# The first attention unit's loads and a bias column, moved across a stage boundary

### What does this kernel compute?

```python
x1 = _ln(x) * (1.0 + scale1) + shift1
qkv = (x1 @ qkv_w + qkv_b).reshape(Bc, Tc, 3, H, DH)
q, k, v = (qkv[:, :, 0], qkv[:, :, 1], qkv[:, :, 2])
attn = jnp.einsum('bthd,bshd->bhts', q, k) * scale
attn = jax.nn.softmax(attn, axis=-1)
attn_out = jnp.einsum('bhts,bshd->bthd', attn, v).reshape(Bc, Tc, INNER)
attn_out = attn_out @ out_w + out_b
x = x + gate1 * attn_out
```

### What does the change do?

The buffers of unit 0 are allocated before `finish_kv`; its queries and keys lie in the memory of `x1`, which nothing reads after `finish_kv` has made x2 from it. The SyncE stream of `finish_kv` loads unit 0 behind the store of the 17th tile of the last block, after it has waited for the stores of that block's first twelve tiles; 31 tiles are still to be stored. These loads stand in the same stream as the stores. Nothing in `finish_kv` waits for them. `attend2` starts with unit 1. TensorE makes the bias column before it waits for the last block's input, ahead of that block's 48 tiles. The semaphores of the loads are allocated earlier too.

```diff
+def load_unit(sp, g, u, what):
+
+    hg, bg = divmod(u, 4)
+    s = u % AHEAD
+    if what == "q":
+        sp.dma_start(g.q_raw[s].rearrange("p h n b t -> p (h n b t)"),
+                     g.q_dram[hg, bg].rearrange("d h n x -> d (h n x)")).then_inc(g.d_q[s], 16)
+    elif what == "k":
+        sp.dma_start(g.k2[s].rearrange("p h n b t -> p (h n b t)"),
+                     g.k_dram[hg, bg].rearrange("d h n x -> d (h n x)")).then_inc(g.d_k[s], 16)
+    else:
+        for n in range(4):
+            values = g.v_dram[n, bg].rearrange("(b t) c -> t b c", b=BB)
+            sp.dma_start(g.v2[s][TB * n:TB * n + TB, :, :], values[:, :, 512 * hg:512 * hg + 512]).then_inc(g.d_v[s], 16)
...
                 store_tile(sp, g, m, i, stage[:, v % RING, :]).then_inc(d_tile[v % RING], 16)
+                if v == LEFT + 16:
+                    for w in range(LEFT + 12 - RING, LEFT + 12):
+                        sp.wait_ge(d_tile[w % RING], 16 * (w // RING + 1))
+                    load_unit(sp, g, 0, "q")
+                    load_unit(sp, g, 0, "k")
+                    load_unit(sp, g, 0, "v")
...
-            pe.wait_ge(xl_ready, 2 * C)
-            for v in range(LEFT, len(todo)):
-                tile(v)
             pe.wait_ge(g.d_ow, 16)
             for c in range(C):
                 for h in range(H2):
                     last = M.matmul(bank[0][:, c:c + 1], g.ow_raw[:, h, P * c:P * c + P], g.vec[:, V_VB + h:V_VB + h + 1],
                                     start=(h == 0), stop=(h == H2 - 1))
             last.then_inc(bias_full, 1)
+            pe.wait_ge(xl_ready, 2 * C)
+            for v in range(LEFT, len(todo)):
+                tile(v)
...
-            for u in range(UNITS):
-                hg, bg = divmod(u, 4)
+            for u in range(1, UNITS):
...
+            first = g.x1[:, :, :, :].rearrange("p t c b -> p (t c b)").rearrange(
+                "p (s h n b t) -> p s h n b t", s=2, h=4, n=4, b=BB)
+            g.q_raw, g.k2 = [first[:, 0]], [first[:, 1]]
+            g.v2 = [sb(scan, "v2_0", [P, BB, 512])[:, :, :]]
```

More of the change, by code:

```diff
@@ L44 @@
 EARLY = 3
+AHEAD = 3
 RING = 6
@@ L1337, in attend2 @@
     sem = lambda name: ctx.enter_context(nc.semaphore(name))
-    HG, UNITS, GROUPS, AHEAD, PR = 4, 16, 64, 3, 4
+    HG, UNITS, GROUPS, PR = 4, 16, 64, 4
     ow_h = sb("ow_hi", [P, HG, D], F32R)
@@ L1342, in attend2 @@
     o_l = sb("o2_lo", [P, 2, HG, 512], F32R)
-    q_raw = sb("q2_raw", [P, AHEAD, HG, 4, BB, TB])
+    for s in range(1, AHEAD):
+        g.q_raw.append(sb(f"q2_raw{s}", [P, HG, 4, BB, TB])[:, :, :, :, :])
+        g.k2.append(sb(f"k2_{s}", [P, HG, 4, BB, TB])[:, :, :, :, :])
+        g.v2.append(sb(f"v2_{s}", [P, BB, 512])[:, :, :])
+    q_raw, k2, v2, d_q, d_k, d_v = g.q_raw, g.k2, g.v2, g.d_q, g.d_k, g.d_v
     q2 = sb("q2", [P, 2, HG, BB, T])
-    k2 = sb("k2", [P, AHEAD, HG, 4, BB, TB])
-    v2 = sb("v2", [P, AHEAD, BB, 512])
     prob = sb("prob2", [P, PR, HG, T])
@@ L1353, in attend2 @@
     owh_ready, owl_ready = sem("owh_ready"), sem("owl_ready")
-    d_q, d_k, d_v = ([sem(f"d_{n}{i}") for i in range(AHEAD)] for n in "qkv")
     q_turned = sem("q_turned")
@@ L1369, in _ @@
         def _(sp):
-            for u in range(UNITS):
-                hg, bg = divmod(u, 4)
+            for u in range(1, UNITS):
                 if u >= AHEAD:
                     sp.wait_ge(q_turned, 4 * (u - AHEAD + 1))
-                sp.dma_start(q_raw[:, u % AHEAD, :, :, :, :].rearrange("p h n b t -> p (h n b t)"),
-                             g.q_dram[hg, bg].rearrange("d h n x -> d (h n x)")).then_inc(d_q[u % AHEAD], 16)
+                load_unit(sp, g, u, "q")
                 if u >= AHEAD:
                     sp.wait_ge(s_full, 4 * (u - AHEAD + 1))
-                sp.dma_start(k2[:, u % AHEAD, :, :, :, :].rearrange("p h n b t -> p (h n b t)"),
-                             g.k_dram[hg, bg].rearrange("d h n x -> d (h n x)")).then_inc(d_k[u % AHEAD], 16)
+                load_unit(sp, g, u, "k")
                 if u >= AHEAD:
                     sp.wait_ge(o_full, 4 * (u - AHEAD + 1))
[L1382 to L1385, removed]
+                load_unit(sp, g, u, "v")
         @block.tensor
@@ L1398, in scores @@
                     last = M.matmul(SB[v % 3][:, T * h:T * h + T], q2[:, u % 2, h, b, :],
-                                    k2[:, u % AHEAD, h, :, b, :], start=True, stop=True)
+                                    k2[u % AHEAD][:, h, :, b, :], start=True, stop=True)
                 last.then_inc(s_full, 1)
@@ L1416, in valued @@
                 for h in range(HG):
-                    last = M.matmul(OB[v % 2][:, T * h:T * h + T], v2[:, u % AHEAD, b, D2 * h:D2 * h + D2],
+                    last = M.matmul(OB[v % 2][:, T * h:T * h + T], v2[u % AHEAD][:, b, D2 * h:D2 * h + D2],
                                     probT[:, v % 2, T * h:T * h + T], start=True, stop=True)
@@ L1462, in turn @@
                     act.wait_ge(s_full, 4 * (u - 1))
-                A.activation(q2[:, u % 2, h, :, :].rearrange("p b (n t) -> p n b t", n=4), q_raw[:, u % AHEAD, h, :, :, :],
+                A.activation(q2[:, u % 2, h, :, :].rearrange("p b (n t) -> p n b t", n=4), q_raw[u % AHEAD][:, h, :, :, :],
                              ACT.Copy).then_inc(q_turned, 1)
@@ L2107, in layers @@
             g.out_b2 = sb(scan, "out_b2", [P, C])
+            g.d_q, g.d_k, g.d_v = ([scan.enter_context(nc.semaphore(f"d_{n}{i}")) for i in range(AHEAD)] for n in "qkv")
+            first = g.x1[:, :, :, :].rearrange("p t c b -> p (t c b)").rearrange(
+                "p (s h n b t) -> p s h n b t", s=2, h=4, n=4, b=BB)
+            g.q_raw, g.k2 = [first[:, 0]], [first[:, 1]]
+            g.v2 = [sb(scan, "v2_0", [P, BB, 512])[:, :, :]]
             g.ow_raw = g.drive[:, 0:T, :, :].rearrange("p t c b -> p (t c b)").rearrange("p (h n) -> p h n", h=H2)
```

### What did one profiled run look like?

How to read it: one execution, slowest core, us unless ns; L and a number is a source line. 1 busy time by engine, 2 the same in 40 slices (tenths; PEclk the granted TensorE clock), 3 DMA queues, 4 the chain that set the end, 5 groups by cost and what they waited for, 6 DMA issues and landing times. The chain is left out here.

```text
span 1746.9 us, 47635 instructions
## 1 busy us (share of the span) xinstructions
PE 1397.5 (80%) x16714; PEld 1071.3 (61%) x16714; DVE 1227.8 (70%) x6993; ACT 827.1 (47%) x3110; POOL 315.7 (18%) x616
## 2 busy tenths in 40 slices
PE   6889874445589969995998977888888589999865
PEld 4377643334456646663666866777776367777764
DVE  4357769999999999998995215555554556676754
ACT  3557843332445454554553226555553644444322
POOL 1015521111211121112111022222220301111110
PEclk8979995555579968996998979999999698989855
DMA  3000000110013202320335569566521300000000
GB/s 128 0 1 2 2 22 29 50 50 2 2 62 110 92 32 82 109 92 14 103 107 193 196 205 284 153 167 189 158 84 49 85 1 3 3 12 6 15 15 14
DMA packets 102839, 127.64 MB, mean 73 GB/s; under 512 B 6109, under 2 KB 79433, under 8 KB 97353
## 3 DMA queue, kind: packets, MB, share of 16 engines
q1 hardware_dynamic: 102128, 122.46, 22.6%
q0 software_dynamic: 272, 2.10, 0.6%
q10 hardware_dynamic: 200, 0.05, 0.0%
HBM read 70.06 MB, written 54.53 MB: 71 GB/s over the span
## 5 line engine op out<-in xcount | busy, mean ns | idle before, releaser
L999 PE MATMUL bank<-s_tanh_hi,coup_hi 128*128 128x16 f16 x2048 | 136.6, 176 | 164.3 <-ACT s_tanh_hi L989 163.0
L999 PEld LDWEIGHTS bank<-s_tanh_hi,coup_hi 128*128 128x128 f16 x2048 | 90.3, 102 | 267.2 <-ACT s_tanh_hi L989 262.6
L1476 ACT ACTIVATE prob<-bank,neg_max 128x128 f32<-128x128 f32 x256 | 90.7, 366 | 123.2 <-DVE neg_max L1510 123.2
L910 POOL TENSOR_SCALAR s_p_scaled<-s_p 128x32 f32<-128x32 f32 x128 | 37.5, 293 | 577.1 <-DVE s_p L893 556.0
L999 PE MATMUL bank<-s_tanh_lo,coup_hi 128*128 128x16 f16 x2048 | 136.0, 176 | 2.2
L989 ACT ACTIVATE s_tanh_hi<-s_s 128x32 f16<-128x32 f32 x256 | 58.7, 229 | 163.1 <-DVE s_s L827 158.8
L1522 DVE TENSOR_TENSOR o_lo<-bank,o_hi 128x512 fp32r<-128x512 f32 x64 | 44.3, 692 | 120.8 <-ACT o_hi L1487 120.8
L999 PE MATMUL bank<-s_tanh_hi,coup_lo 128*128 128x16 f16 x2048 | 127.2, 171 | 0.0
L659 PE MATMUL bank<-x_hi,w_hi 128*128 128x512 f32 x256 | 120.6, 471 | 2.5 <-DVE x_lo L1169 2.5
L999 PEld LDWEIGHTS bank<-s_tanh_lo,coup_hi 128*128 128x128 f16 x2048 | 89.1, 101 | 33.1 <-DVE s_tanh_lo L821 0.8
L1756 PE MATMUL bank<-h_hi,w_h_hi 128*128 128x16 f16 x1536 | 91.2, 172 | 21.6 <-DVE h_hi L1974 21.6
(11 more groups left out here) (307 smaller groups left out, 4457.4 us busy)
## 6 DMA issues: line engine op xcount, KB each, us to landing
queries<-tile_stage SPq DMA_DIRECT2D x64, 256.0 KB, 2.3
keys<-tile_stage SPq DMA_DIRECT2D x64, 256.0 KB, 2.3
values<-tile_stage SPq DMA_DIRECT2D x64, 256.0 KB, 2.4
q_raw<-queries SPq DMA_DIRECT2D x16, 1024.0 KB, 9.7
k<-keys SPq DMA_DIRECT2D x16, 1024.0 KB, 12.0
v<-values SPq DMA_DIRECT2D x64, 256.0 KB, 6.4
x<-in_L_cond_qkv_w_dram SPq DMA_DIRECT2D x6, 1024.0 KB, 5.0
x_tok<-in_x_dram SPq DMA_DIRECT2D x4, 512.0 KB, 5.6
```

Of the source, the lines that this page charges most:

```text
L910: G.tensor_scalar(p_scaled, p, P_IN_P, None, MUL).then_inc(pool_done, 1)
L999: ins = nc.tensor.matmul(coupled[:, B * m:B * m + B], w[:, o:o + P], th[:, B * c:B * c + B], start=(first and c == 0 and m == 0), stop=(la ...
L1476: last = A.activation(prob[:, i % PR, h, :], SB[i % 3][:, T * h:T * h + T], ACT.Exp, bias=neg_max[:, i % PR, h:h + 1], accum_out=sums[:, i ...
```

### How fast was the old version?

| | before |
|---|---|
| profiled execution, time | 1748.66 us |
| profiled execution, span | 1746.9 us |
| TensorE busy | 1397.5 us (80%) |
| VectorE busy | 1227.8 us (70%) |
| ScalarE busy | 827.1 us (47%) |
| mean granted TensorE clock | 0.841 |
| DMA engines in 1000 to 1018 us of the span | busy 0.60, 198 GB/s |
| tile store (256 KB), issue to landing, median | 2.3 to 2.4 us |
| first load of attend2 issued at | 1029.96 us |
| group copies `prob` normalised by GpSimd | 64, one takes 1041 ns |

### What happened to the run time?

About level: a run takes 0.37% less time than it did.

| | before | after |
|---|---|---|
| median (lowest to highest), 11 runs each | 1752.91 us (1748.57 to 1757.31) | 1745.88 us (1742.57 to 1750.24) |
| ratio, 95% interval | | 0.9963 (0.9948 to 0.9978) |
| profiled execution, time | 1748.66 us | 1750.24 us |
| profiled execution, span | 1746.9 us | 1748.5 us |

The kernel is faster by 0.37%, 7.0 us, and the time lies in the stated range. The two profiled executions don't show this gain: before's was one of its quick ones, after's its slowest of 11.

The account below looks back on a forecast made before the run. TensorE was taken to pace the last block's tiles at 1.36 us each. Bias move loses 0.8 us, the load gains 8 us in all, limited by GpSimd; 5.5 us net gives 1747.4 us, range 1741.5 to 1753.0.

Parts of the forecast that it names:

- the stated range: Whole kernel: predicted to take between 1741.5 and 1753.0 us, with 1747.4 us as the single figure.
- The load takes the wait for queries and keys off the start of the attention: Attention's start: scores 5.8 us earlier, only four query copies (2.19 us) ahead; unit 1's 2.26 us wait goes; 8 us in all.
- Behind it GpSimd would limit the first groups: Attention's first groups: GpSimd, busy with x then clearing semaphores, lets the first transposes come only 1 to 5 us earlier.
- 5.5 + 0.8 = 6.3: Whole change: 5.5 us taken as net gain; moving the bias alone was put at a loss of 0.8 us.
- Moving the bias column would start the attention 0.8 us later: End of the stage before the attention: attention starts near 1030.8 instead of 1029.96, a loss of 0.8 us.
- 2.4 hidden in a wait: Ahead of the last block's tiles: TensorE idled there, so the 9.5 us bias column delays the tiles' end by only 7.1 us.
- a tail of 3.5 us: Behind the last tile: nothing then hides the last copy, its issue and landing, about 3.5 us.
- Ring and banks: Last block's tiles: staging ring of six and five banks give about 10 us slack against 3 MB loads of about 10 us.

Follow-up runs that it names:

- second set: The changed kernel, unaltered, timed again beside new runs of the kernel before: 1746.93 us against 1748.50, ratio 0.9991.
- the loads apart: The changed kernel with unit 0's three loads issued eight tiles apart, 1 MB at a time: 1745.18 us against 1748.50 for the kernel before, ratio 0.9980.

### Why the prediction came out where it did

The main cause of the gain is the early load of the attention's first unit. With the load alone, the bias column left where it was, the kernel was 3.0 us faster (ratio 0.9983, 0.9971 to 0.9996); with the bias column moved alone it was 3.5 us slower (1.0020, 1.0009 to 1.0032). In all profiles with the early load and the attention otherwise as it was, the exponentials of the sixth group (4 heads of one batch) begin 24.5 to 25.2 us after the stage's first load; without it 29.2 and 30.2.

How much of the measured 7.0 us this explains stays open. By the traces the change costs 4.2 us in the stage before the attention (8.2 in the execution where the clock was low earlier) and gives back 4.7 in the first six groups, which is about nothing; the load alone cost 4.9 us there and gave back the same 4.7. What makes these traces shorter lies behind the sixth group: 2.4 and 3.3 us for the change, 2.7 for the load alone. There the granted clock fell to 0.50 in the kernel before, behind two of the three places where the attention splits its next output weights, at 1.4 us each; in both executions of the change it stayed at 1.00 at these two and fell at the third. Two other kernels with the early load, the bias column moved further ahead in one and VectorE's subtractions made later in the other, had those falls as before, so it is not shown that the load brings the difference about; the forecast had no such term. With it the traces give 2.9 us for the change in its second execution (nothing in the first, where the clock was low earlier) and 2.5 for the load alone, where 1.6 (second set; 0.9979 to 1.0004) and 3.0 were measured, and a loss of 3.6 for the bias column alone, where 3.5 was measured.

The times of the two halves sum to 0.5 us slower. A gain between none and 4 us agrees with all this; the remainder of the first figure is in no trace. It lies mostly in the kernel before, whose medians in three sets were 1752.91, 1749.61 and 1748.50 us; the last two sets come from two chips, and the chip of the first is not on record.

Point by point:

- **The load takes the wait for queries and keys off the start of the attention.** Right. The scores begin 2.26 us after the stage begins, as four query copies of 2.19 us would have it; before it was 9.26 us. The wait for the second unit's queries went too.
- **Behind it GpSimd would limit the first groups, busy with x and then clearing semaphores.** This step failed. Clearing the semaphores cost at most 0.52 us. The limit was VectorE: its two subtractions for ow_lo, the remainder of the output weights, took 1.56 us before and now 6.16, because they ran beside GpSimd's additions to x, and the first group's maximum waits behind them. Before, the wait for the loads had kept them apart but for 0.4 us. The first normalisation came 11.35 us after the stage began instead of 13.87: 2.5 us earlier, within the 1 to 5 forecast, but held back by VectorE. With these subtractions moved behind the fourth group, where DMA was as busy but no such addition ran, they took 2.11 us, the first exponential came 5.09 us after the stage began instead of 9.55, and the sixth group 2.3 us earlier. So the attention's start gave 4.7 us, where the forecast had 5.5 + 0.8 = 6.3 from its start on (its 5.5 us already had the loss of 0.8 taken off).
- **Moving the bias column would start the attention 0.8 us later.** The terms were 9.54 us of work, 2.4 hidden in a wait and a tail of 3.5 us. The tail measured 3.5 us. The work did not: 11.3 to 11.6 us in three executions and 13.65 in two, since part or all of it ran at 1.2 GHz. This is the mis-sized term. Measured: the stage lengthened by 3.3 us with the bias column moved alone, and by 4.2 and 8.2 with the whole change; of these 1.8 and 2.3 are the tiles, of which the first eleven products ran at 1.2 GHz instead of the first seven, and which stopped for 0.55 and 1.21 us behind the load.
- **Ring and banks would cover the 3 MB ahead of the stores.** Not quite. Copies waited up to 8.7 us for staging buffers, and TensorE stopped for 0.55 to 1.80 us; in one execution, that of the load alone, the clock fell behind the stop and the tiles took 3.9 us longer. With the loads issued 1 MB at a time the stop was gone.
- **The total, 1747.4 us.** Measured 1745.88, inside the range of 1741.5 to 1753.0. That it is near is in good part luck: the loss was put 3 to 7 us too small and the gain 1.6 us too large, and by the terms that it named the forecast would have been "no change".

### What carries over to other kernels?

Before a wait is taken away, look at what it kept apart: here VectorE's subtractions, with two inputs in SBUF, and GpSimd's additions ran into each other as soon as the loads no longer stood between them. A block of products with one moving column is not priced by its duration elsewhere; look at the granted clock at which it would begin, and at what follows it. When a change moves work in time, compare the granted clock stage by stage far behind it as well: here 2.4 to 3.3 us lay there. And a load queued ahead of stores should be cut so that one piece fits the slack of the staging ring.

### What did the runs show of the hardware?

- TensorE's clock fell from 1.00 to 0.50 while it counted as busy without a gap, under weight loads of 128 columns followed by one moving column. The same 64 passes took 9.54, 9.83, 11.30, 11.47, 11.48, 11.60 and twice 13.65 us, by how much of them ran at full clock. The stop of TensorE shortly ahead of the last block left the clock at either level: low behind 1.81 us in the change and 1.82 with the loads apart, full behind 1.82 with the load alone and 1.56 in the change again. The Trainium skill (page "TensorE: Matmul & The Clock Gate", section "What's actually happening") says that the gate's window runs free and "doesn't reset when your kernel starts"; the spread between executions of one program agrees.
- Behind the same weight split of the attention, with the same work, the clock fell in some executions and not in others: 0.54 and 1.00 over six us, at a price of 1.4 us for the four groups there.
- A VectorE subtraction of 128 x 512 with two SBUF inputs took 0.7 us alone and 4.09 us beside a GpSimd addition of 128 x 2048, and GpSimd's addition grew from 3.61 to 4.05 us by one subtraction. In the profile both count as busy time of the instruction that waits, not as idle time before it.
